# Tiles turned by 32x32 quarters on VectorE everywhere, another order of its loop, and small transposes into SBUF

## What was changed

The transposed copy in DRAM goes. Every tile but the first is loaded by quarters from the rows and transposed by one VectorE instruction; tile 0 is loaded into a buffer of its own and transposed there in turn 8 of the attention's pipeline. The columns of x are taken in another order within this transpose (whole runs of 32), and the weights are stored to match; the router's transposes on TensorE read runs of 128 columns in place of every fourth column. In the loop VectorE's transpose of x comes behind the sixteen transposes of the hidden tile, which write to SBUF, and ScalarE's first SiLU comes ahead of its copy of the hidden tile. In the attention's pipeline VectorE takes the low part of a weight piece one turn later, and the router's matmuls of the last two tiles move behind the third up span of tile 0.

```diff
+def load_quarters(act, io_rows, to, loaded):
+    for b in range(QUARTERS):
+        act.dma_start(to[b * Q:(b + 1) * Q, :].rearrange("t (a c) -> t a c", c=P),
+                      io_rows[:, b * P:(b + 1) * P].rearrange("(a t) c -> t a c", t=Q)).then_inc(loaded, 16)
+
+def turn_quarters(nc, to, rows):
+    return nc.vector.transpose(to[:, :].rearrange("p (k a t) -> p a k t", k=KD, a=QUARTERS),
+                               rows[:, :].rearrange("p (a k d) -> p a k d", a=QUARTERS, k=KD))
...
@@ attention, sync
-            sp.wait_ge(xn2T_ready, i + 1)
-            sp.dma_start(io["xn2T"][i], xn2T[:, i % 2, :, :]).then_inc(xn2T_out[i % 2], 16)
@@ attention, scalar
-                    act.wait_ge(xn2T_out[i % 2], 16 * (i // 2))
                 nc.scalar.activation(xn2T[:, i % 2, :, :], turned(xn_bank), ACT.Copy).then_inc(xn2T_ready, 1)
-                if i == 0:
-                    nc.scalar.activation(keep["xT"][0][:, :, :], turned(xn_bank), ACT.Copy).then_inc(keep["x_hi"], 1)
...
+            if t == 6:
+                act.wait_ge(at_ready, HEADS)
+                load_quarters(act, io["xn2"][0:P, :], first_rows, first_in)
+            if t == 9:
+                act.wait_ge(first_done, 1)
+                nc.scalar.activation(keep["xT"][0][:, :, :], first_turned[:, :].rearrange("p (k n) -> p k n", k=KD),
+                                     ACT.Copy).then_inc(keep["x_hi"], 1)
...
             if t == 17:
                 act.wait_ge(pads_set, 16 * (ROUTED // 3))
-                act.wait_ge(xn2T_out[1], 16)
-                act.dma_start(keep["xg"][:, :], io["xn2T"][1].rearrange("p k n -> p (k n)")).then_inc(keep["x_in"], 16)
+                load_quarters(act, io["xn2"][P:2 * P, :], keep["xg"], keep["x_in"])
@@ attention, tensor
-                if i == 1:
-                    pe.wait_ge(keep["x_lo"], 1)
                 for k in range(KD):
                     last = nc.tensor.transpose(xn_bank[:, k * P:(k + 1) * P],
-                                               xn[:, i % 2, :].rearrange("p (n k) -> p k n", k=KD)[:, k, :],
-                                               ident[:, :])
+                                               xn[:, i % 2, k * P:(k + 1) * P], ident[:, :])
...
-            i = t - 4
-            if 0 <= i < TILES:
+            for i in {TILES + 2: (), TILES + 3: (TILES - 2, TILES - 1)}.get(t, (t - 4,) if t >= 4 else ()):
...
+                pe.wait_ge(keep["x_lo"], 1)
                 up_span(nc, keep, pe, 0, 0, 0)
@@ attention, vector
-            if t == 4:
+            if t == 8:
+                dve.wait_ge(first_in, 16 * QUARTERS)
+                turn_quarters(nc, first_turned, first_rows).then_inc(first_done, 1)
+            if t == 10:
                 dve.wait_ge(keep["x_hi"], 1)
-                nc.vector.tensor_tensor(keep["xT"][1][:, :, :], turned(xn_bank), keep["xT"][0][:, :, :].bitcast(F32),
-                                        ALU.subtract).then_inc(keep["x_lo"], 1)
-            for piece in PIECE_AT.get(t, ()):
+                nc.vector.tensor_tensor(keep["xT"][1][:, :, :], first_turned[:, :].rearrange("p (k n) -> p k n", k=KD),
+                                        keep["xT"][0][:, :, :].bitcast(F32), ALU.subtract).then_inc(keep["x_lo"], 1)
+            for piece in PIECE_AT.get(t - 1, ()):
                 low_piece(nc, keep, dve, piece)
+        for piece in PIECE_AT[TILES + 3]:
+            low_piece(nc, keep, dve, piece)
@@ feed-forward
-    hturn = keep["pair"][:, 0:(HC + 1) * P].rearrange("p (k n) -> p k n", n=P)
+    hturn_bank = keep["pair"][:, 0:(HC + 1) * P].rearrange("p (k n) -> p k n", n=P)
+    hturn_sb = sb("hturn", [P, HC + 1, P], AT_Z + 3264)
...
+    def hturn(s):
+        return hturn_sb if by_vector(s) else hturn_bank
@@ feed-forward, scalar
         def iteration(s, up=True, turn=True, down=True, routed_down=False, loop=None):
-            if down and by_vector(s - 1):
-                h_high(s - 1)
             for c in range(3):
...
-                if c == 0 and down and not by_vector(s - 1):
+                if c == 0 and down:
                     h_high(s - 1)
@@ feed-forward, vector
         def turn_x(s):
-            if comes_turned(s):
+            if isinstance(s, int) and s >= STEPS:
                 return
-            dve.wait_ge(x_in, loads_until(s))
-            nc.vector.transpose(xturn_bank[:, :].rearrange("p (k a t) -> p a k t", k=KD, a=QUARTERS),
-                                xg[:, :].rearrange("p (a d k) -> p a k d", a=QUARTERS, k=KD)).then_inc(x_turned, 1)
+            dve.wait_ge(x_lo, s)
+            dve.wait_ge(x_in, 16 * QUARTERS * s)
+            turn_quarters(nc, xturn_bank, xg).then_inc(x_turned, 1)
...
         def iteration(s, up=True, turn=True):
-            if up and not by_vector(s - 1):
+            if up:
                 mult(s, 0)
             h_low(s - 1)
-            if up and by_vector(s - 1):
-                mult(s, 0)
-            if up and by_vector(s - 1):
+            if turn and not by_vector(s - 1):
+                turn_x(s + 1)
+            if up:
                 mult(s, 1)
-            if turn:
-                turn_x(s + 1)
-            if up and not by_vector(s - 1):
-                mult(s, 1)
-            if up:
                 mult(s, 2)
             if turn:
                 x_low(s + 1)
-            if up:
+            if by_vector(s):
                 turn_h(s)
+                turn_x(s + 2)
...
+        dve.wait_ge(keep["xn2T_ready"], TILES)
+        turn_x(1)
         mult(0, 0)
...
         mult(1, 0)
         h_low(0)
+        turn_x(2)
         probabilities()
```

More of the change, by code:

```diff
@@ L189, in attention @@
     zeros = sb("zeros", [P, D], AT_XG)
+    first_rows, first_turned = sb("first_rows", [P, D], AT_B + 55808), sb("first_turned", [P, D], AT_B + 57856)
     stats = sb("stats", [P, 3 * TILES, 6], AT_STATS)
@@ L217, in attention @@
     zT_hi, zT_ready, wo_done, x2_ready = sem("zT_hi"), sem("zT_ready"), sem("wo_done"), keep["x2_ready"]
-    xn2_ready, xn2_turned, xn2T_ready = sem("xn2_ready"), sem("xn2_turned"), sem("xn2T_ready")
-    xn2_out, xn2T_out, pads_set = keep["xn2_out"], keep["xn2T_out"], keep["pads_set"]
+    xn2_ready, xn2_turned, xn2T_ready = sem("xn2_ready"), sem("xn2_turned"), keep["xn2T_ready"]
+    xn2_out, pads_set = keep["xn2_out"], keep["pads_set"]
+    first_in, first_done = sem("first_in"), sem("first_done")
     logits_done = keep["logits_done"]
@@ L732, in route_and_feed_forward @@
     hT = [sb("hT_hi", [P, HC + 1, P], AT_XT, F32R), sb("hT_lo", [P, HC, P], AT_END, F32R)]
[L733 to L740, removed]
+    small = sb("small", [P, 5, TILES], AT_XN + 2560)
+    ends = sb("ends", [P, 2, E], AT_XN + 2880)
+    expert = sb("expert", [P, ROUTED], AT_XN + 2944)
+    gate_of = sb("gate_of", [P, 2, TILES], AT_XN + 3104)
+    slot = sb("slot", [P, 2 * TILES], AT_XN + 3232, I32)
+    parity = sb("parity", [P, ROUTED], AT_XN + 3360, I32)
+    needs = sb("needs", [P, 2, ROUTED], AT_XN + 3520, I32)
+    free_at = sb("free_at", [P, 2, E - 1], AT_XN + 3840, I32)
     out_sb = sb("out_sb", [P, D], AT_Y)
@@ L764, in route_and_feed_forward @@
     shared_tile = list(range(FIRST)) + [None] * ROUTED + list(range(FIRST, TILES))
[L766 to L774, removed]
+    def hturn(s):
+        return hturn_sb if by_vector(s) else hturn_bank
     def by_vector(s):
         return not isinstance(s, int) or FIRST <= s <= FIRST + ROUTED - 2
-    def x_source(s):
-        return xg[:, :] if comes_turned(s) else xturn_bank[:, :]
     def pair(i):
@@ L886, in scalar @@
     def scalar(act):
[L887 to L892, removed]
         def load_x(s, loop=None):
             if loop is not None:
[L897 to L910, removed]
-        def x_high(s):
-            if comes_turned(s):
[L914 to L917, removed]
+                load_quarters(act, io["slots"][bass.ds(loop * P, P), :], xg, x_in)
+            elif s < STEPS:
+                if s == FIRST:
+                    for q in range(4):
+                        act.wait_ge(tile_out[q], 32 * TILES // 4)
+                i = shared_tile[s]
+                rows_ = io["slots"][(s - FIRST) * P:(s - FIRST + 1) * P, :] if i is None else io["xn2"][i * P:(i + 1) * P, :]
+                load_quarters(act, rows_, xg, x_in)
+        def x_high(s):
+            act.wait_ge(x_turned, s)
+            nc.scalar.activation(xT[0][:, :, :], xturn_bank[:, :].rearrange("p (k n) -> p k n", k=KD),
                                  ACT.Copy).then_inc(x_hi, 1)
@@ L923, in h_high @@
                 act.wait_ge(down_done, s)
-            nc.scalar.activation(hT[0][:, :, :], hturn, ACT.Copy).then_inc(h_hi, 1)
+            nc.scalar.activation(hT[0][:, :, :], hturn(s)[:, :, :], ACT.Copy).then_inc(h_hi, 1)
         def iteration(s, up=True, turn=True, down=True, routed_down=False, loop=None):
-            if down and by_vector(s - 1):
-                h_high(s - 1)
             for c in range(3):
@@ L977, in scalar @@
         for q in range(2):
```

(32 more changed lines are left out.)

## The program it belongs to

```python
def _L0_ffn_ref(x, sw1, sw2, sw3, ew1, ew2, ew3, wr):
    shared = jax.nn.silu(x @ sw1.T) * (x @ sw3.T) @ sw2.T      # hidden size 682
    probs = jax.nn.softmax(x @ wr.T, axis=-1)
    top_p, top_i = jax.lax.top_k(probs, 2)
    top_p = top_p / jnp.sum(top_p, axis=-1, keepdims=True)
    gates = jnp.sum(jax.nn.one_hot(top_i, 8, dtype=x.dtype) * top_p[..., None], axis=-2)
    h = jax.nn.silu(jnp.einsum('bsd,ehd->bseh', x, ew1)) * jnp.einsum('bsd,ehd->bseh', x, ew3)
    eo = jnp.einsum('bseh,edh->bsed', h, ew2)
    return shared + jnp.einsum('bsed,bse->bsd', eo, gates)
x = x + jnp.tanh(g_xattn[0]) * _L0_xattn_ref(_layernorm(x), ctx_2048, ctx_2048, ...)
x = x + jnp.tanh(g_ffn[0]) * _L0_ffn_ref(_layernorm(x), ...)
```

## Where the time went without the edit

| | |
|---|---|
| time, median of 3 runs | 865.54 us (863.84 to 865.71) |
| the profiled execution's own time | 867.71 us |
| its span | 865.9 us |
| TensorE busy | 843.6 us (97%) |
| VectorE busy | 630.4 us (73%) |
| GpSimd busy | 372.0 us (43%) |
| ScalarE busy | 267.8 us (31%) |
| TensorE busy between 350 and 750 us (in the loop) | 99.4 to 99.5 us of each 100 |
| TensorE busy between 115 and 150 us | 32.37 of 35 us |
| TensorE busy between 190 and 230 us | 37.60 of 40 us |
| TensorE busy between 820 and 866 us | 40.16 of 46 us |

### One profiled run, no edit

How to read it: one execution, slowest core, us unless ns; L and a number is a source line. 1 busy time by engine, 2 the same in 40 slices (tenths; PEclk the granted TensorE clock), 3 DMA queues, 4 the chain that set the end, 5 groups by cost and what they waited for, 6 DMA issues and landing times.

```text
span 865.9 us, 15059 instructions
## 1 busy us (share of the span) xinstructions
PE 843.6 (97%) x4238; PEld 732.0 (85%) x4239; DVE 630.4 (73%) x1365; ACT 267.8 (31%) x585; POOL 372.0 (43%) x463
## 2 busy tenths in 40 slices
PE   6999999999999999999999999999999999999997
PEld 5888888998888888888888888888888888888885
DVE  5453588887484447888888888888898888852773
ACT  3454423334523322222222222222222322222211
POOL 2111013222026629394953949394491770003560
PEclk8999999999999999999999999999999999999999
DMA  9982313433429935363542636364262431114591
GB/s 329 395 334 62 117 49 135 147 135 125 155 86 323 322 118 165 86 177 118 166 133 59 195 87 187 96 177 120 85 190 73 120 106 44 42 48 134 171 296 56
DMA packets 84418, 129.11 MB, mean 149 GB/s; under 512 B 9888, under 2 KB 32032, under 8 KB 84384
## 3 DMA queue, kind: packets, MB, share of 16 engines
q1 hardware_dynamic: 45616, 82.72, 30.3%
q10 hardware_dynamic: 33648, 29.18, 10.4%
q0 software_dynamic: 5120, 16.78, 5.6%
HBM read 87.22 MB, written 41.42 MB: 149 GB/s over the span
## 4 chain that ended last, share of the span: by engine, by line
PE 88%; POOL 4%; DVE 4%; issue 2%; DMA 1%; ACT 1%; POOLq 0%; ACTq 0%; DVEq 0%
PE bank L147 45%; PE bank L1025 20%; PE bank L472 4%; PE bank L562 3%; PE pair L495 3%; POOL w L844 2%; PE bank L481 2%; PE bank L458 1%; PE bank L1027 1%; PE pair L472 1%; PE bank L587 1%; PE pair L1016 1%; POOL w L834 1%; PE bank L465 1%; DMA places<-routed_rows,slot 1%
## 5 line engine op out<-in xcount | busy, mean ns | idle before, releaser
L147 PE MATMUL bank<-w,xT_hi 128*128 (+2 forms) x1320 | 299.5, 368 | 0.0
L147 PEld LDWEIGHTS bank<-w,xT_hi 128*128 128x128 f32 x1320 | 248.7, 188 | 24.0
L1108 DVE STREAM_TRANSPOSE pair<-hid 32x192 f32<-32x192 f32 x608 | 236.4, 389 | 7.7
L844 POOL TENSOR_TENSOR w<-places,w 128x512 fp32r<-128x512 f32 (+1 forms) x136 | 174.1, 1283 | 0.7
L1025 PE MATMUL bank<-w,hT_hi 128*128 (+1 forms) x550 | 173.3, 396 | 0.0
L147 PE MATMUL bank<-w,xT_lo 128*128 (+2 forms) x660 | 168.8, 377 | 4.0 <-POOL w L844 1.1
L147 PEld LDWEIGHTS bank<-w,xT_lo 128*128 128x128 f32 x660 | 120.7, 188 | 30.1 <-issue 18.6
L834 POOL CAST w<-places 128x512 fp32r<-128x512 f32 (+1 forms) x128 | 77.1, 610 | 143.0 <-POOLq L870 125.9
L1025 PEld LDWEIGHTS bank<-w,hT_hi 128*128 128x128 f32 x550 | 104.0, 189 | 22.7
L1025 PE MATMUL bank<-w,hT_lo 128*128 (+1 forms) x275 | 108.8, 396 | 2.4 <-DVE hT_hi L1131 2.4
L1098 DVE TENSOR_TENSOR hid<-hid,bank 128x228 f32<-128x228 f32 x165 | 60.6, 387 | 65.5 <-ACT hid L963 62.4
(11 more groups left out here) (166 smaller groups left out, 950.2 us busy)
## 6 DMA issues: line engine op xcount, KB each, us to landing
places<-in_w_up SPq DMA_DIRECT2D x100, 256.0 KB, 2.9
places<-in_w_down SPq DMA_DIRECT2D x60, 256.0 KB, 2.9
slot_rows<-zeros SPq DMA_DIRECT2D x13, 768.0 KB, 11.2
xg<-slot_rows ACTq DMA_DIRECT2D x156, 64.0 KB, 1.9
routed_rows<-out_sb ACTq DMA_DIRECT2D x39, 256.0 KB, 2.7
x_landing<-in_x SPq DMA_DIRECT2D x16, 256.0 KB, 7.6
places<-in_ctxT SPq DMA_DIRECT2D x4, 1024.0 KB, 12.2
places<-in_x SPq DMA_DIRECT2D x16, 256.0 KB, 3.0
```

Source lines behind the costliest of these rows:

```text
L147: mm = nc.tensor.matmul(keep["banks"][c][:, 0:n], xT[a][:, k, :], moving, start=(g == 0 and k == 0), stop=(g == 2 and k == KD - 1))
L844: nc.gpsimd.tensor_tensor(part(keep, 1, version % 2, piece - 1), raw(keep, n), part(keep, 0, version % 2, piece - 1).bitcast(F32), ALU.sub ...
L1108: last = nc.vector.transpose(hturn[b * Q:(b + 1) * Q, :, a * Q:(a + 1) * Q], hid[a * Q:(a + 1) * Q, HT:].rearrange("p (k n) -> p k n", n=P ...
```

## A guess before measuring

TensorE was taken to set the time in the routed-tile loop, which gives nothing; at most 4.0 us of waits won elsewhere, less 1.0 us in step 1 and 0.3 us, gave 865.5 - 2.7 = 862.8 us, range 859.0 to 867.0 us.

## Measured

Change in run time: +6.2%.

The changed kernel takes 920.0 us (median, 916.4 to 920.83), the kernel before 865.62 us in the same runs: ratio 1.062, 95% interval 1.0607 to 1.0634. It is 54.4 us slower, far outside the range of the prediction.

The account below looks back on a forecast made before the run.

Parts of the forecast that it names:

- Wherever they write, in SBUF or in PSUM, they can only give VectorE slack.: Routed-tile loop: sixteen small transposes, 389 ns each, are hidden behind TensorE's matmuls, so the loop gives nothing.
- The sum: Whole kernel: at most 4.0 us of waits won, 1.0 us lost, 0.3 us taken off, leaving 2.7 us won.
- The chain to the down matmuls has a microsecond of slack: Routed-tile loop: about one microsecond of slack was expected to hold with x's 1108 ns transpose behind the small ones.
- The waits of TensorE in the attention part and at the seam: Attention part and its seam: TensorE's waits for xT_lo and xn go or shrink, together at most 4.0 us won.
- the two waits for xT_lo: Attention part, 1.6 us, goes with tile 0's own buffer; seam, 0.9 us, is covered by moved router matmuls.
- those for xn: Attention part: two waits, 1.5 us, go or shrink as VectorE subtracts a weight piece one turn later.
- Tiles turned on VectorE: Shared steps: 1.1 us of VectorE per tile; most have room, but step 1 shows it nearly in full, plus 1.0 us.
- The sum of the rest: Whole kernel: minus 3.0 us, less 0.3 us because a removed wait partly comes back as the next: 2.7 us won.

## Afterwards

### Why the prediction was wrong

The main cause of the 54.4 us is a data path that the prediction didn't look at. Once the small transposes write to SBUF, VectorE's subtraction for the low part of the hidden tile has both inputs in SBUF, and it doesn't get on while GpSimd runs its splits of the next expert's weights, which read SBUF. The subtraction takes 0.83 us when GpSimd is quiet and up to 11.4 us when it isn't; four such waits and one of 6.2 us, and shorter ones, make up most of the 46.9 us for which TensorE stands waiting for it (before: 2.4 us). With the small transposes alone written to PSUM again the changed kernel took 866.15 us in place of 920.0 us; with them alone moved to SBUF in the kernel before it took 925.9 us; with only the first input of the subtraction and of the instruction behind it read from PSUM, the changed kernel took 862.16 us; and with GpSimd writing constants in place of the splits and reading nothing, 860.82 us. The Trainium skill states this on its page "SBUF — State Buffer", section "Who interferes with whom": a VectorE instruction with two SBUF inputs contends with a GpSimd instruction that reads SBUF, and whichever is second is blocked. The four runs agree with that, and so does the trace in both directions: where VectorE's subtraction got in ahead of GpSimd's next cast, that cast took 1.21 us in place of 0.61 us. The page speaks of a block until the other instruction ends; in the four long waits here it lasted through a gapless run of twelve GpSimd instructions.

Point by point:

- *"Wherever they write, in SBUF or in PSUM, they can only give VectorE slack."* This is the step that failed: the prediction took it that the place of the small transposes' output could only help. It is true of the transposes themselves (389 to 369 ns), and says nothing of who reads the tile next. The page of the kernel before had what was needed: the subtraction at 824 ns with its inputs `pair,hT_hi`, one in PSUM and one in SBUF, and GpSimd busy for 174.1 us with a two-input instruction on SBUF in the same stretch. Moving `pair` to SBUF put the two on one path.
- *The sum had no term for TensorE's clock.* Behind the long waits TensorE runs some microseconds at 1.2 GHz (the granted clock is 0.50 from 385.3 to 395.5 us, where a wait of 8.94 us ends at 391.2 us, and 1.00 in the loop before the change); the down matmuls are busy 12.7 us longer in all.
- *The chain to the down matmuls has a microsecond of slack, so the new order costs nothing.* Wrong as well, in a way that the main loss hides. With the small transposes in PSUM, the changed kernel took 866.15 us with the loop's new order and 860.51 us with its old order: 5.6 us between them. TensorE doesn't wait for the hidden tile in either, but in the long steps (every second one) it comes to the next up span later in the new order, which makes them 12.0 us against 11.7 us. Why it comes later stays open. With the faster transposes into SBUF and no hold-up this loss isn't there (435.3 us for the 38 steps against 435.2 us).
- *The waits of TensorE in the attention part and at the seam are worth at most 4.0 us.* 3.1 us less idle was measured there: the two waits for xT_lo (1.6 and 0.9 us) are gone from the list of waits, and those for xn went from 1.5 to 0.8 us. With the router's transposes, which took 9.7 us in place of 10.4 us and for which the sum had no term, it came to some 4 us.
- *Tiles turned on VectorE cost 1.0 us in step 1 and nothing in the other shared steps.* With the transposes in PSUM and the old order, that step went from 12.28 to 13.18 us, counted from down matmuls to down matmuls, and the seven behind it stayed at 11.81 us. The 0.9 us is near the 1.0 us, and partly by luck: reading runs of 32 columns the transpose took 0.73 us there and not 1.1 us, and VectorE stood for 0.20 us ahead of it until the tile's load had landed.
- *The sum of the rest, 2.7 us won.* With the transposes in PSUM and the old order, the change won 5.2 us by the medians, and 6.9 us between the two profiled executions (867.71 and 860.82 us). By the starts of the same matmuls, these 6.9 us are 0.4 us ahead of 40 us, 4.0 us in the attention part and at the seam, 1.5 us in the loop, for which the prediction had nothing and whose cause was not looked for, and 1.9 us in the last two steps (18.8 us in place of 20.7 us), less 0.9 us in step 1. Of the 1.9 us, 1.5 us are the last step, and they are not shown to come from the change. TensorE was granted a clock of 0.50 from 858.3 to 861.7 us in the kernel before, while it worked on its last down matmuls, and 1.00 at that place in the other. The run with the first inputs from PSUM had 0.50 there too (852.2 to 855.6 us), and a last step of 8.22 us where the kernel before had 8.20 us; the run with GpSimd writing constants, the same there for TensorE, had 6.65 us.

### What to carry to other kernels

When a tile moves between PSUM and SBUF, go through everything that reads it, not only what writes it, and count for each VectorE instruction how many of its inputs are then in SBUF. Where GpSimd reads SBUF in the same stretch, leave one of two inputs in PSUM (a shorter run of GpSimd there may do as well, but was not tried). And when an engine's program is put in another order "off the critical path", time that alone: here the order cost 5.6 us with the small transposes in PSUM, and the large loss of the other part covered it.

### What the runs showed of the hardware that was not expected

- Four times VectorE's held-up instruction was not let in between two of GpSimd's: it stood for 11.4 us while GpSimd went through casts of 0.6 us and subtractions of 1.3 us back to back. Elsewhere it got in behind a single one (1.50 us at 622.17 us, with a subtraction of GpSimd that ended at 622.99 us). What decides between the two was not settled.
- GpSimd kept its pace during the long holds and was itself held up at the short ones: nine of its 128 casts took 1.21 us, where the median is 0.61 us and none took over 0.68 us before the change, and four of its 136 subtractions took 1.76 to 1.87 us, where the mean was 1.28 us.
- A 128x512 fp32 transpose by 32x32 blocks on VectorE took 1108 ns reading every fourth column and 724 ns reading runs of 32 columns, both into PSUM.
- With the change, the loop's steps alternate, 11.15 and 11.7 us with the transposes in PSUM and the old order, where a step took 11.4 to 11.6 us before; the mean is the same within 0.05 us. The cause stays open.
